# Sixteen batches of attention and experts on one core: PV in two banks, and work moved from VectorE to ScalarE with new orders

## The chip, the cores and the metric

The kernel runs on one core of a Trainium2 chip. The metric is the device time of one execution, in microseconds. A core has TensorE (PE), VectorE (DVE), ScalarE (ACT), GpSimd (POOL) and SyncE (SP); each works through its own queue in order, and they wait for each other by semaphores.

## The reference

```python
def _layernorm(x, axis=-1, eps=1e-05):
    m = jnp.mean(x, axis=axis, keepdims=True)
    v = jnp.var(x, axis=axis, keepdims=True)
    return (x - m) / jnp.sqrt(v + eps)

# attention: x (16, 256, 128), 16 heads of 8
q, k, v = proj(Wq, bq), proj(Wk, bk), proj(Wv, bv)
attn = jnp.einsum('bhld,bhrd->bhlr', q, k) * scale
dist = jnp.clip(jnp.arange(L)[None, :] - jnp.arange(L)[:, None], -64, 8) + 64
rel = jnp.einsum('bhld,lrd->bhlr', q, dist_emb[dist]) * scale
attn = jax.nn.softmax(attn + rel, axis=-1)
out = jnp.einsum('bhlr,bhrd->bhld', attn, v)
out = out.transpose(0, 2, 1, 3).reshape(B, L, H) @ Wo.T + bo

# experts: 8, inner width 64, the best one for each row
logits = x @ gate_w.T
sel, rw = jnp.argmax(logits, -1), jax.nn.sigmoid(jnp.max(logits, -1))
for e in range(8):
    xs = x * (rw * (sel == e))[:, None]
    out = out + ((xs @ w_up[e].T) * jax.nn.silu(xs @ w_gate[e].T)) @ w_down[e].T

x = x + attention(_layernorm(x))
x = x + experts(_layernorm(x))
```

## The kernel before

There are 16 batches of 256 rows (two tiles of 128). The loop body of each engine is a function `step_all` that is written out by hand; it runs for the steps 2 to 14 and works in one step on several batches at once. With `i0` the batch of the step, `m1` and `m2` are the two before it, `i1`, `i2` and `i3` the next three. The code before and after the loop (the first and last part) is written out too. The order of the calls is the order on the engine, and nothing else sets it.

For one batch the work goes as follows. `ln1_stats` and `ln1_aggregate` on VectorE give mean and variance (MV1), `rstd1` on GpSimd one over the deviation (RS1), `norm1` the normalised rows (XNF), and `rows1` on GpSimd cuts them into two f16 parts (XN). `x_turn` transposes them on TensorE, ScalarE copies them to XT, and `project_qk` and `values` project them. ScalarE adds the biases (QKF), GpSimd cuts (QK), and `queries` spreads the queries over the heads' rows by selection matmuls; ScalarE copies each half twice, to QP (with gaps of four, written to HBM as turned_q and read back shifted as R for the relative positions) and to QD (loaded into Z). The scores of 16 heads come in 16 chunks of a bank. They are computed twice: in `max_chunk`, whose maxima VectorE takes (`maxima`, MXR), and, once the maxima M are joined (`max_join` MXC, a transpose on TensorE, `max_cut` MN, `max_scale` M) and loaded into a row of Z by SyncE, in `score_chunk`, which subtracts them and whose exponentials ScalarE writes to PT. Each kind has two PSUM banks (MX and SC), so chunk n waits until chunk n-2 was read. `pv` multiplies PT by the values VS, whose ninth column of ones gives the sums, in two halves of eight heads. `out_turn` (OT), `out_norm` (RD), `out_scale` (ON) and `out_back` (OC) on VectorE normalise and transpose back; `attention` on GpSimd cuts, `project_out` and `attended` give X2.

The second norm goes the same way (ST2, MV2, `rstd2`, `norm2` X2F, `rows2` X2N, `x2_turn`, X2T). `logits`, and four small VectorE operations (LMX, LLT, LIX, LID), choose the expert; `experts` spreads LID over the rows, ScalarE copies EID, `masks` makes eight masks MK, and `rows_mask` multiplies X2T by them (XM) for `gate_up`, 24 matmuls a tile. `gates_scale` multiplies the result by the weight (GUF), `gate_tanh` (GE), `hidden_gate` (GS) and `hidden_product` (HF) follow, GpSimd cuts H (`hidden`), `h_turn` and `turned_h` give HT, `hidden_masks` and `hidden_mask` MH and HM, and `down` and `result` end the batch.

PSUM has eight banks: MX0, MX1, SC0, SC1, PO, BA, BB, BC. Both halves of `pv` are written to PO, so the second waits until VectorE read the first. `values` uses BC. On SyncE's queue the loads for the next batches stand in a row, each behind its wait: in the first part `write_keys`, `write_queries` and `load_r` of batch 2 stand ahead of `load_m` of batch 1. The warm-up matmuls of `WARM_UPS` compute nothing that is used.

## Time and profile before

| | us |
|---|---|
| median of 3 runs | 525.01 |
| lowest, highest | 521.79, 525.81 |
| the profiled execution | 526.83 |
| its span, first to last instruction | 525.0 |

| engine | busy us | share of the span |
|---|---|---|
| TensorE | 436.2 | 83% |
| VectorE | 428.4 | 82% |
| ScalarE | 260.3 | 50% |
| GpSimd | 173.7 | 33% |

A busy TensorE isn't TensorE at its peak, as matmuls overlap and their ends are modelled. The span is cut below by the operation MXC, which VectorE does once per batch. Times in the rows are from the start of the span.

### The profile page before, as it was taken

How to read it: one execution, taken by the hardware profiler on the slowest of the kernel's cores; microseconds unless marked ns; L12 is line 12 of the kernel's file. 1: busy time of each engine (PE TensorE's matmuls, PEld its weight loads, DVE VectorE, ACT ScalarE, POOL GpSimd, SP SyncE). 2: the span in 40 equal slices, each digit the busy share in tenths (PEclk: the TensorE clock that was granted, in tenths of full speed). 3: DMA queues.
4: the chain of work that ended last, by engine and by line, in shares of the span. 5: the costliest groups of instructions: out<-in, count | busy, mean ns of one | idle time of the engine just before them, and what ended most of it. 6: DMA issues, size and time to landing. Idle time of an engine off the chain costs nothing. (4 is left out here: it accounts for less than half of the span.)

```text
span 525.0 us, 19050 instructions
## 1 busy us (share of the span) xinstructions
PE 436.2 (83%) x7990; PEld 369.2 (70%) x7990; DVE 428.4 (82%) x1057; ACT 260.3 (50%) x497; POOL 173.7 (33%) x250
## 2 busy tenths in 40 slices
PE   7878759888979898888979888888889797987766
PEld 3767639686867768676868778676868687786645
DVE  5866627989889888899889898889898898877686
ACT  6541807383744636373736546363837456242610
POOL 4524523343324242333434152423433241120310
PEclk9996988999999999999999999999999999989987
DMA  7210361735362626336352436254363526200000
GB/s 263 62 24 1 104 152 65 193 110 140 100 148 65 172 73 185 83 109 160 105 142 85 137 91 174 73 152 115 105 151 100 151 60 156 64 11 14 2 11 21
DMA packets 56949, 54.17 MB, mean 103 GB/s; under 512 B 7328, under 2 KB 47136, under 8 KB 56736
## 3 DMA queue, kind: packets, MB, share of 16 engines
q1 hardware_dynamic: 46784, 43.78, 29.9%
q10 hardware_dynamic: 10080, 9.18, 6.4%
q8 instruction: 63, 1.03, 0.9%
q14 instruction: 22, 0.18, 0.1%
HBM read 27.71 MB, written 21.10 MB: 93 GB/s over the span
## 5 line engine op out<-in xcount | busy, mean ns | idle before, releaser
L1563 DVE TRANSPOSE_TENSOR_REDUCE MXR<-MX 128x16 f32<-128x512 f32 x256 | 176.3, 703 | 47.5 <-PE MX L505 38.9
L1025 ACT ACTIVATE PT<-SC 128x512 f32<-128x512 f32 x248 | 141.7, 608 | 90.2 <-PE SC L505 87.3
L498 PE MATMUL MX<-Z,K 128*128 128x128 f16 x1056 | 102.1, 222 | 6.7 <-DVE MXR L1563 6.6
L498 PE MATMUL SC<-Z,K 128*128 128x128 f16 x992 | 97.7, 222 | 11.0 <-ACT PT L1025 5.7
L498 PEld LDWEIGHTS MX<-Z,K 128*128 128x128 f16 x1056 | 66.5, 99 | 15.2 <-DVE MXR L1563 11.5
L505 PE MATMUL MX<-R,TZ 128*128 128x64 f16 x1456 | 74.3, 194 | 0.0
L626 PE MATMUL PO<-PT,VS 128*32 128x256 f32 x992 | 60.0, 382 | 16.9 <-DVE OT L1513 15.5
L498 PEld LDWEIGHTS SC<-Z,K 128*128 128x128 f16 x992 | 63.4, 99 | 13.4 <-ACT PT L1025 7.9
L505 PE MATMUL SC<-R,TZ 128*128 128x64 f16 x1360 | 68.9, 193 | 0.0
L505 PEld LDWEIGHTS MX<-R,TZ 128*128 128x128 f16 x1456 | 62.0, 99 | 0.0
L626 PEld LDWEIGHTS PO<-PT,VS 128*32 128x32 f32 x992 | 29.4, 109 | 41.7 <-DVE OT L1513 22.7
L505 PEld LDWEIGHTS SC<-R,TZ 128*128 128x128 f16 x1360 | 57.3, 98 | 0.0
L1711 DVE TENSOR_TENSOR XM<-X2T,MK 128x1024 f16<-128x1024 f16 x64 | 51.1, 839 | 0.4
L484 PE MATMUL BA<-W,XM 128*128 128x128 f16 x248 | 43.4, 220 | 0.4 <-DVE XM L1711 0.2
L485 PE MATMUL BA<-W,XM 128*128 128x128 f16 x248 | 43.2, 219 | 0.0
L486 PE MATMUL BA<-W,XM 128*128 128x128 f16 x248 | 43.2, 219 | 0.0
L1102 ACT ACTIVATE XT<-BB 128x512 f16<-128x512 f16 x12 | 7.2, 597 | 64.5 <-PE BB L651 64.5
L484 PE MATMUL BB<-W,HM 128*128 128x128 f16 x120 | 23.0, 231 | 18.5 <-DVE HM L1588 18.5
L1901 POOL TENSOR_SCALAR OC<-OC 128x256 f16<-128x256 f32 x15 | 6.1, 404 | 86.3 <-DVE OC L1538 86.3
L1913 POOL TENSOR_SCALAR VE<-MV 128x2 f32<-128x2 f32 x16 | 3.5, 218 | 82.5 <-DVE MV L1333 82.5
L1901 POOL TENSOR_SCALAR XN<-XNF 128x256 f16<-128x256 f32 x15 | 16.4, 1093 | 42.0 <-DVE XNF L1338 42.0
L1513 DVE STREAM_TRANSPOSE OT<-PO 128x512 f32<-128x512 f32 x31 | 22.2, 716 | 9.6 <-PE PO L626 9.6
(257 smaller groups left out, 918.3 us busy)
## 6 DMA issues: line engine op xcount, KB each, us to landing
turned_q<-QP SPq DMA_DIRECT2D x28, 512.0 KB, 3.0
R<-turned_q SPq DMA_DIRECT2D x56, 256.0 KB, 4.7
K<-wide_k ACTq DMA_DIRECT2D x14, 384.0 KB, 4.1
Z<-QD ACTq DMA_DIRECT2D x56, 64.0 KB, 3.2
wide_k<-QK SPq DMA_DIRECT2D x14, 192.0 KB, 2.0
XF<-in_x SPq DMA_DIRECT2D x16, 128.0 KB, 2.5
XB<-in_x SPq DMA_DIRECT2D x16, 128.0 KB, 2.3
out<-Y SPq DMA_DIRECT2D x15, 128.0 KB, 3.6
```

Of the source, the lines that this page charges most:

```text
L484: mm(out_ap, stat(0), mov(0), start=start, stop=False, skip_group_check=True)
L485: mm(out_ap, stat(0), mov(1), start=False, stop=False, skip_group_check=True)
L486: return mm(out_ap, stat(1), mov(0), start=False, stop=stop, skip_group_check=True)
L498: last = mm(bank[:, P * g:P * g + P], keys_of, Z[bt.par][:, :, g, QR * lb:QR * lb + QR], start=g == 0, stop=g == NG - 1 and not groups, sk ...
L505: last = mm(outs[:, :, :, q - 8 * lb, :], TZ[:, at:at + P], rel[:, :, :, q, :], start=False, stop=q == groups[-1], skip_group_check=True)
L626: last = mm(pv_bank(bt, half)[32 * j:32 * j + 32, L * gg:L * gg + L], VS[bt.par][:, rt, h, :], PT[:, rt, h, :], start=rt == 0, stop=rt == ...
L1025: copy(PT[:, rt, :, QR * lb:QR * lb + QR], score_bank(bt, n)[:, :].rearrange("p (h l) -> p h l", h=NH), ACT.Exp, scale=SCALE).then_inc(s_e ...
L1102: copy(XT[:, :, :], turned(x_bank(bt)), ACT.Copy).then_inc(s_xt, 1)
L1513: v.transpose(OT[:, 2 * half:2 * half + 2, :, :].rearrange("p g b r -> p (g b r)"), pv_bank(bt, half)[:, :]).then_inc(s_ot, 1)
L1563: v.tensor_reduce(MXR[:, rt, :].rearrange("p (j g b) -> p g j b", j=4, b=8)[:, :, :, lb], MX[n % 2][:, :].rearrange("p (h l) -> p h l", l= ...
L1711: last = v.tensor_tensor(XM[:, s, :, x], X2T[:, s:s + 1, x].to_broadcast([P, NE, P]), MK[:, :, x], ALU.mult)
L1901: g.tensor_scalar(hi, src, 1.0, 0.0, ALU.mult, ALU.add).then_inc(done, 1)
```

## The change

Banks: the second half of `pv` goes to BC (SC0 for the last batch), and `values` to PO (BC for batches 0 and 1). Each waits for what last read its bank.

Moved from VectorE to ScalarE: `values`; `norm1` from batch 4 on; `norm2` and `gates_scale` in the loop. For the norms as scale and bias GpSimd makes -mean/deviation (NM1, NM2), by two small operations more per norm. The 0.5 of the gates' weight moves into RP1. The copy to QD is apart from the one to QP (`queries_short`).

Values' bias: it is no longer added to the values, since the weights of a row add up to one; it goes through Wo once (`bias_of_values`), is added to the output's (`bias_sum`, BO), and `residual` adds BO.

Orders: `max_chunk` 15 and the whole choice of the expert are now in the step before; x_turn stands between the PV halves, `project_qk` between the gate_up tiles; `down`, `x2_turn`, `logits` and `h_turn` come earlier among the chunks; GpSimd cuts the rows of the next batch but two at the end of the step, and then does the residual. In the first part all engines have new orders, and five warm-up matmuls are dropped. In the diff, the first `step_all` is TensorE's, the second GpSimd's; `values`, `norm2` and `gates_scale` are ScalarE's, and `norm1` there has the form of `norm2`.

```diff
-    ("x_turn", 0): 17, ("project_qk", 0): 2, ("queries", 0): 4, ("max_chunk", 1): 5, ("x2_turn", 15): 3, ("logits", 15): 2, ("experts", 15): 2, ("gate_up", 15): 3,
+    ("x_turn", 0): 17, ("project_qk", 0): 2, ("queries", 0): 4, ("x2_turn", 15): 3, ("logits", 15): 2, ("experts", 15): 2, ("gate_up", 15): 3,
...
         def pv_bank(bt, half):
-            return SC[0] if ends(bt) and half == 1 else PO
+            return (SC[0] if ends(bt) else BC) if half == 1 else PO
+
+        def v_bank(bt):
+            return BC if bt.b < 2 else PO
...
             def pv(bt, half):
...
-                if (due := bt.count(2, half)) is not None and not (ends(bt) and half == 1):
-                    pe.wait_ge(s_ot, due)
+                if half == 0:
+                    if bt.by(1).there() and bt.b > 0:
+                        pe.wait_ge(s_v, bt.by(1).count(1, 1))
+                    elif ends(bt):
+                        pe.wait_ge(s_ot, bt.by(-1).count(2, 1))
+                elif bt.by(2).there():
+                    pe.wait_ge(s_qd, bt.by(2).count(2, 2))
+                elif bt.b == NB - 2:
+                    pe.wait_ge(s_ot, bt.by(-1).count(2, 2))
...
+            def bias_of_values():
+                pe.wait_ge(s_rtmp, 9)
+                mm(BB[:, 0:D], BVAL.to_broadcast([P, P]), WF[:, WO:WO + D], start=True,
+                   stop=True).then_inc(s_bo_full, 1)
...
             def step_all(trip, u):
...
                 score_chunk(m1, 14)
-                max_chunk(i0, 15)
                 score_chunk(m1, 15)
...
                 pv(m1, 0)
+                x_turn(i2)
                 pv(m1, 1)
                 values(i1)
-                x_turn(i2)
                 gate_up(m2, 0)
+                project_qk(i2)
                 gate_up(m2, 1)
-                project_qk(i2)
...
+            def values(bt):
...
+                act.wait_ge(s_v_full, bt.count(1, 1))
...
+                copy(VS[bt.par][:, :, :, 0:C],
+                     v_bank(bt)[:, 0:NT * D].rearrange("p (t h c) -> p t h c", t=NT, c=C), ACT.Copy).then_inc(s_v, 1)
+
+            def norm2(bt):
...
+                act.wait_ge(s_rs2, bt.count(3, 3))
+                act.wait_ge(s_x2, bt.count(1, 1))
+                act.wait_ge(s_x2n, bt.by(-1).count(2, 2))
+                for t in range(NT):
+                    copy(X2F[:, t, :], X2[bt.par][:, t, :], ACT.Identity, scale=RS2[:, t, :],
+                         bias=NM2[:, t, :]).then_inc(s_x2f, 1)
+
+            def gates_scale(bt):
...
+                act.wait_ge(s_gu_full, bt.count(1, 1))
...
+                for t in range(NT):
+                    last = copy(GUF[:, t, :, :].rearrange("p a i -> p (a i)"), BA[:, D * t:D * t + D], ACT.Copy,
+                                scale=RP1[:, t:t + 1])
+                last.then_inc(s_guf, 1)
...
-                g.tensor_scalar(VE2[:, :, :], MV2[:, :, 1:2], EPS, None, ALU.add).then_inc(s_rs2, 1)
-                pool.wait_ge(s_rs2, bt.count(2, 1))
-                g.tensor_tensor(RS2[:, :, :], VE2[:, :, :], HALF[:, :, :], ALU.pow).then_inc(s_rs2, 1)
+                g.tensor_scalar(VE2[:, :, 1:2], MV2[:, :, 0:1], -1.0, None, ALU.mult)
+                g.tensor_scalar(VE2[:, :, 0:1], MV2[:, :, 1:2], EPS, None, ALU.add).then_inc(s_rs2, 1)
+                pool.wait_ge(s_rs2, bt.count(3, 1))
+                g.tensor_tensor(RS2[:, :, :], VE2[:, :, 0:1], HALF[:, :, :], ALU.pow).then_inc(s_rs2, 1)
+                pool.wait_ge(s_rs2, bt.count(3, 2))
+                g.tensor_tensor(NM2[:, :, :], VE2[:, :, 1:2], RS2[:, :, :], ALU.mult).then_inc(s_rs2, 1)
...
             def step_all(trip, u):
...
-                rows1(i2)
-                residual(m1)
                 attention(m1)
                 qk(i2)
                 hidden(m2)
                 rstd2(m1)
                 rows2(m1)
-                rstd1(Batch(trip, u + 3))
+                rstd1(i3)
+                rows1(i3)
+                residual(i0)
```

TensorE, around the start of a turn, before: the last score chunk, the expert number's spread (LID), the transpose of the maxima (MXC), and PV (PO<-PT,VS), with the values' projection (BC<-W,XT) behind it.

```order
L498 MATMUL MX<-Z,K 128x128 x4
L505 MATMUL MX<-R,TZ 128x4x4x4 x8
L498 MATMUL SC<-Z,K 128x128 x4
L505 MATMUL SC<-R,TZ 128x4x4x4 x8
L789 MATMUL BB<-I,LID 128x128 x2
L780 MATMUL BA<-I,MXC 128x128
L626 MATMUL PO<-PT,VS 32x256 x32
L484 MATMUL BC<-W,XT 128x128
```

The same place of the changed kernel.

```order
L514 MATMUL MX<-R,TZ 128x4x4x4 x8
L507 MATMUL SC<-Z,K 128x128 x8
L514 MATMUL SC<-R,TZ 128x4x4x4 x8
L814 MATMUL BB<-I,LID 128x128 x2
L805 MATMUL BA<-I,MXC 128x128
L642 MATMUL PO<-PT,VS 32x256 x16
L672 MATMUL BB<-I,XN 128x128 x4
L642 MATMUL BC<-PT,VS 32x256 x16
L493 MATMUL PO<-W,XT 128x128
```

The last maxima chunk stands ahead of both last score chunks, PV is split over two banks with x_turn between, and the values go to PO.

VectorE, from the masked rows to the first maxima of the next batch, before.

```order
L1711 TENSOR_TENSOR XM<-X2T,MK 128x8x128 x2
L1549 TENSOR_TENSOR VS<-BC,BR 128x32x8
L1521 RECIPROCAL RD<-OT 128x32
L1527 TENSOR_TENSOR ON<-OT,RD 128x4x8x8
L1538 STREAM_TRANSPOSE OC<-ON 128x256
L1418 SCALAR_TENSOR_TENSOR GUF<-BA,RP 128x256
L1563 TENSOR_REDUCE MXR<-MX 128x4x4 x2
L1492 SCALAR_TENSOR_TENSOR GS<-GE,GUF 128x128
L1502 SCALAR_TENSOR_TENSOR HF<-GS,GUF 128x128
```

The same place of the changed kernel.

```order
L1803 TENSOR_TENSOR XM<-X2T,MK 128x8x128 x2
L1621 RECIPROCAL RD<-OT 128x32
L1627 TENSOR_TENSOR ON<-OT,RD 128x4x8x8
L1638 STREAM_TRANSPOSE OC<-ON 128x256
L1669 TENSOR_SCALAR MH<-EID,SMALL 128x256 x4
L1655 TENSOR_REDUCE MXR<-MX 128x4x4
L1592 SCALAR_TENSOR_TENSOR GS<-GE,GUF 128x128
L1602 SCALAR_TENSOR_TENSOR HF<-GS,GUF 128x128
L1655 TENSOR_REDUCE MXR<-MX 128x4x4 x2
```

Values and gates are gone, the hidden masks (MH) stand ahead of the chunks, and the product (HF) follows the first maxima, not the second.

ScalarE, among the exponentials (PT<-SC) of a turn, before.

```order
L1118 ACTIVATE HT<-BB 128x512
L1025 ACTIVATE PT<-SC 128x16x32 x5
L1110 ACTIVATE X2T<-BA 128x512
L1025 ACTIVATE PT<-SC 128x16x32 x3
L1171 ACTIVATE REX<-LMX 128x2
```

The same place of the changed kernel.

```order
L1150 ACTIVATE HT<-BB 128x512
L1052 ACTIVATE PT<-SC 128x16x32 x2
L1212 ACTIVATE X2F<-X,NM,RS 128x128 x2
L1052 ACTIVATE PT<-SC 128x16x32
L1092 ACTIVATE QP<-BC 128x4x128
L1052 ACTIVATE PT<-SC 128x16x32
L1100 ACTIVATE QD<-BA 128x512
L1052 ACTIVATE PT<-SC 128x16x32
L1142 ACTIVATE X2T<-BA 128x512
```

The hidden rows' copy is earlier; the second norm and the second half of the queries stand between single exponentials.

## Rows read from the trace of the kernel before

**Rows 1.** The page: busy us, share of the span and instructions of each engine.

```profile
PE 436.2 (83%) x7990; PEld 369.2 (70%) x7990; DVE 428.4 (82%) x1057; ACT 260.3 (50%) x497; POOL 173.7 (33%) x250
```

**Rows 2.** Timeline, VectorE: start, length, engine, line; batches 2 and 15.

```profile
95.86 0.29 DVE L1672 TENSOR_TENSOR MXC<-MXR 128x128 f32<-128x128 f32 x1
...
474.71 0.29 DVE L1672 TENSOR_TENSOR MXC<-MXR 128x128 f32<-128x128 f32 x1
```

**Rows 3.** Table of stages, one turn: length, busy us of each engine, clock, DMA.

```profile
241.70:270.80 29.10, 25.14 (x487) 21.55 (x487) 25.88 (x66) 15.54 (x30) 10.29 (x15) 1.00 0.43 121
```

**Rows 4.** Who TensorE waited for in that turn: total, times, longest.

```profile
PE BB L484 <- DVE HM L1588: 1.2, 1, 1.2
PE PO L626 <- DVE OT L1513: 1.0, 1, 1.0
PE BB L789 <- DVE LID L1664: 0.8, 1, 0.8
```

**Rows 5.** Timeline, TensorE, same turn; idle time before a row in brackets.

```profile
240.55 0.40 PE L505 MATMUL SC<-R,TZ 128*128 128x64 f16 x8
...
242.31 1.93 PE L626 MATMUL PO<-PT,VS 128*32 128x256 f32 x32
245.20 1.93 PE L626 MATMUL PO<-PT,VS 128*32 128x256 f32 x32 [0.96 <-DVE OT L1513]
247.07 0.23 PE L484 MATMUL BC<-W,XT 128*128 128x128 f16 x1
...
247.41 0.39 PE L651 MATMUL BB<-I,XN 128*128 128x128 f16 x4
247.63 0.22 PE L484 MATMUL BA<-W,XM 128*128 128x128 f16 x1
...
251.16 0.39 PE L498 MATMUL MX<-Z,K 128*128 128x128 f16 x4
```

**Rows 6.** Timeline, VectorE, same turn.

```profile
245.06 2.17 DVE L1711 TENSOR_TENSOR XM<-X2T,MK 128x1024 f16<-128x1024 f16 x2
...
247.84 1.25 DVE L1711 TENSOR_TENSOR XM<-X2T,MK 128x1024 f16<-128x1024 f16 x2
...
253.12 0.34 DVE L1492 SCALAR_TENSOR_TENSOR GS<-GE,GUF 128x128 f32<-128x128 f32 x1
253.50 1.46 DVE L1502 SCALAR_TENSOR_TENSOR HF<-GS,GUF 128x128 f32<-128x128 f32 x1
```

**Rows 7.** Timeline, ScalarE, same turn: the last exponential.

```profile
240.99 0.60 ACT L1025 ACTIVATE PT<-SC 128x512 f32<-128x512 f32 x1
```

**Rows 8.** Groups of VectorE, whole span: count, busy us, mean ns, idle before.

```profile
L1338 DVE TENSOR_SCALAR XNF<-XF,MV,RS 128x128 f32<-128x128 f32 x32 | 10.4, 369 | 0.3 <-issue 0.3
...
L1549 DVE TENSOR_TENSOR VS<-BC,BR 128x256 f32<-128x256 f32 x16 | 6.7, 416 | 0.0
L1418 DVE SCALAR_TENSOR_TENSOR GUF<-BA,RP 128x256 f32<-128x256 f32 x15 | 6.4, 424 | 1.7 <-PE BA L486 0.7
```

**Rows 9.** Groups of ScalarE, whole span.

```profile
L1135 ACT ACTIVATE QKF<-BC,SMALL 128x256 f32<-128x256 f32 x24 | 9.9, 461 | 0.0
...
L1194 ACT ACTIVATE GE<-GUF 128x128 f32<-128x128 f32 x15 | 4.6, 309 | 50.9 <-DVE GUF L1418 50.9
```

**Rows 10.** Timeline, GpSimd, same turn.

```profile
253.41 1.41 POOL L1903 TENSOR_TENSOR QK<-QKF,QK 128x640 f16<-128x640 f32 x1
...
258.69 0.71 POOL L1926 TENSOR_TENSOR RS<-VE,HALF 128x2 f32<-128x2 f32 x1
```

**Rows 11.** Timeline of the first part: TensorE, ScalarE.

```profile
40.05 0.63 PE L498 MATMUL MX<-Z,K 128*128 128x128 f16 x4
...
51.94 0.27 PE L484 MATMUL BA<-XT,W 128*128 128x256 f16 x1
...
60.36 1.33 ACT L1065 ACTIVATE QP<-BC 128x512 f16<-128x512 f32 x1
...
76.15 0.61 PE L498 MATMUL SC<-Z,K 128*128 128x128 f16 x4 [5.14 <-DMA Z<-M]
```

More of the change, by code:

```diff
@@ L46 @@
 NQK = 2 * L + P
-NSMALL = 15 + NT * NE
+NSMALL = 16 + NT * NE
 HALF_L = L // 2
@@ L837, in step_all @@
                 max_chunk(i1, 3)
+                queries(i2, 0)
                 score_chunk(i0, 3)
-                queries(i2, 0)
+                h_turn(m2)
                 max_chunk(i1, 4)
@@ L1067, in queries, with queries_short @@
                      ACT.Copy).then_inc(s_qp, 1)
+            def queries_short(bt, half):
+                if not bt.there():
+                    return
                 copy(QD[:, 2 * half:2 * half + 2, :],
@@ L1214, in step_all @@
                 turned_x1(i2)
+                values(i1)
+                qk(i2)
+                gates_scale(m2)
                 gate_tanh(m2)
-                qk(i2)
-                for n in range(4):
-                    exps(i0, n)
+                exps(i0, 0)
+                exps(i0, 1)
+                exps(i0, 2)
                 queries(i2, 0)
+                exps(i0, 3)
+                queries_short(i2, 0)
+                turned_h(m2)
                 exps(i0, 4)
                 exps(i0, 5)
+                norm2(m1)
+                exps(i0, 6)
                 queries(i2, 1)
-                exps(i0, 6)
-                turned_h(m2)
-                for n in range(7, 12):
+                exps(i0, 7)
+                queries_short(i2, 1)
+                exps(i0, 8)
+                turned_x2(m1)
+                for n in range(9, 12):
                     exps(i0, n)
-                turned_x2(m1)
+                weight_tanh(m1)
                 exps(i0, 12)
+                norm1(i3)
+                weight_sum(m1)
                 exps(i0, 13)
@@ L1232, in _ @@
             qk_first()
+            values(x0)
             queries(x0, 0)
@@ L1248, in _ @@
             turned_x1(x2)
-            exps(x0, 0)
-            exps(x0, 1)
-            exps(x0, 2)
+            values(x1)
             qk(x2)
-            for n in range(3, 9):
+            for n in range(0, 3):
                 exps(x0, n)
             queries(x2, 0)
-            exps(x0, 9)
+            exps(x0, 3)
+            queries_short(x2, 0)
+            exps(x0, 4)
             queries(x2, 1)
-            for n in range(10, 16):
+            exps(x0, 5)
+            queries_short(x2, 1)
+            for n in range(6, 16):
                 exps(x0, n)
@@ L1262, in _ @@
             stack_queries(x2)
-            for n in range(0, 4):
-                exps(x1, n)
+            values(x2)
+            exps(x1, 0)
+            exps(x1, 1)
             turned_x1(x3)
-            exps(x1, 4)
-            exps(x1, 5)
+            exps(x1, 2)
+            exps(x1, 3)
             qk(x3)
-            for n in range(6, 10):
+            for n in range(4, 8):
                 exps(x1, n)
             queries(x3, 0)
+            exps(x1, 8)
+            queries_short(x3, 0)
+            exps(x1, 9)
+            queries(x3, 1)
             exps(x1, 10)
-            queries(x3, 1)
+            queries_short(x3, 1)
             exps(x1, 11)
@@ L1276, in _ @@
             exps(x1, 12)
+            weight_tanh(x0)
+            norm1(Batch(0, 4))
+            weight_sum(x0)
             exps(x1, 13)
@@ L1715, in step_all @@
             def step_all(trip, u):
-                i2, i1, i0, m1, m2 = [Batch(trip, u + k) for k in (2, 1, 0, -1, -2)]
-                i3 = Batch(trip, u + 3)
-                logits_less(m2)
-                logits_number(m2)
-                maxima(i0, 15)
-                logits_first(m2)
+                i3, i1, i0, m1, m2 = [Batch(trip, u + k) for k in (3, 1, 0, -1, -2)]
                 max_join(i0)
@@ L1773, in _ @@
             norm1(x1)
-            values(x0)
             for k in range(4):
@@ L1778, in _ @@
             relative_block(4)
-            for n in range(NCH):
+            for n in range(10):
+                maxima(x0, n)
+            ln1_stats(x2)
+            ln1_aggregate(x2)
+            maxima(x0, 10)
+            maxima(x0, 11)
+            relative_block(5)
+            maxima(x0, 12)
+            relative_block(6)
+            norm1(x2)
+            for n in range(13, NCH):
                 maxima(x0, n)
             max_join(x0)
+            maxima(x1, 0)
             max_cut(x0)
             max_scale(x0)
-            relative_block(5)
-            relative_block(6)
-            ln1_stats(x2)
-            ln1_aggregate(x2)
-            maxima(x1, 0)
-            maxima(x1, 1)
-            values(x1)
-            norm1(x2)
-            for n in range(2, NCH):
+            for n in range(1, 5):
+                maxima(x1, n)
+            bias_sum()
+            for n in range(5, NCH):
                 maxima(x1, n)
             max_join(x1)
+            ln1_stats(x3)
+            ln1_aggregate(x3)
             max_cut(x1)
             max_scale(x1)
-            ln1_stats(x3)
+            norm1(x3)
             out_turn(x0, 0)
-            ln1_aggregate(x3)
             out_turn(x0, 1)
```

265 lines of the change are left out of this document (145 added, 120 removed).

## The prediction

> **What bounds the kernel now.** I read the page's busy shares first [rows 1]: TensorE is busy 83% of the span, VectorE 82%, ScalarE 50%, and no engine is full. So the time is made by waits between engines, and the question is how long one turn of the loop takes. The joining of the maxima (MXC, once per batch) marks the turns [rows 2]: from the one of batch 2 at 95.86 to the one of batch 15 at 474.71 there are 13 turns, 378.85 us, 29.14 each. The rest is a first part of 95.9 us and a last part of 50.3 us. One turn, by the table of stages [rows 3]: TensorE 25.14 of 29.10 us, VectorE 25.88, ScalarE 15.54. TensorE's missing 3.96 us are, by the list of waits, 1.2 for the masked hidden rows (HM), 1.0 for the transpose that frees the PV bank (OT), 0.8 for the expert number (LID) [rows 4]; 0.96 is left for smaller ones. I take the start of the last score group of a turn, 240.55, as zero [rows 5]. PV's first half then starts at +1.76, its second at +4.65 after its wait, the gate and up projections at +7.08, and the next batch's first maxima chunk at +10.61. Up to there the turn is a chain TensorE, VectorE, TensorE; from there to +29.1 it is 18.5 us of interleaved chunks.
>
> **Part 1, the first 10.61 us of a turn.** LID is now made before the last maxima, so it is gone as a wait. What is late next is the last exponential: score chunks 14 and 15 stand side by side, an exponential takes 0.6 [rows 7], and it starts some 0.45 after the start of the last score group (240.99 for the exponential against 240.55 for the group). PV can start at +1.2 instead of +1.76. A half lasts 1.87 in issue (245.20 to 247.07 [rows 5]); the halves have a bank each, so the 0.96 goes. With x_turn (0.22) between them the second half ends at 1.2 + 1.87 + 0.22 + 1.87 = 5.15, values (0.34) at 5.5. Does VectorE have the first masked rows (XM) by then? PV's first half lands at 3.13, OT (0.6, what lies between the two XM pairs) to 3.85, XM 1.25 to 5.1: yes, provided that XM takes the 1.25 of its second pair and not the 2.17 of the first [rows 6]. The first pair overlaps GpSimd's cutting of XN and its XBB; both are moved to the end of the turn, so I take 1.25. The masks are made from EID, which ScalarE now writes at about +1.4, behind the last exponential; they have until 3.1, when OT can start, so that wait costs nothing. Gate_up twice and project_qk are 3.4 of issue: 247.63 to 251.16 [rows 5] is 3.53, with a short gap between the two tiles. The second tile comes last and starts at about 7.5; its XM is ready at about 7.1, after OT and XM again behind PV's second half. The first maxima chunk is at 5.5 + 3.4 = +8.9. **Gain 1.7 us a turn.** The values' copy, the scaling of the gates and the shorter queue of VectorE lie beside this chain; ScalarE idles there now.
>
> **Part 2, the chunk phase, 18.5 us.** Taking out its waits, the 1.2 for HM and the 0.9 of smaller ones, leaves 16.4 of work on TensorE. VectorE loses four norm instructions (4 x 0.37 by the row of XNF; X2F has the same form), the values (0.42) and the gates (0.42) per turn [rows 8], 2.3 us, and 0.9 of the XM collision: 25.9 becomes 22.7, so it is no longer the fuller engine. ScalarE gets them: the nearest rows are 0.31 for 128 columns from SBUF and 0.46 for 256 from PSUM [rows 9], so 4 x 0.31 + 0.46 + 2 x 0.31 to 2 x 0.46 = 2.3 to 2.6, and it goes from 15.5 to about 18 per turn. In share that is nothing; in order it is, since the exponentials that free the score banks queue behind these. What is behind what: norm2 waits on ScalarE for NM2, GpSimd's last of now four small operations, with exponential 6 and the second query copy behind it; norm1 stands before exponential 13. Laid out by hand with these durations, maxima 4 end at about +15 and the aggregate at 15.2; GpSimd's four are RS with 0.71 [rows 10] and three shorter ones, 2.1 with the hops (estimate): NM2 at about 17.3, where ScalarE arrives at about 16.8. Half a microsecond of ScalarE's time is lost, part of it reaches TensorE. h_turn waits some 0.3 for the hidden cut behind the QK cut. HM is asked for later than now (down is moved forward by three chunk pairs, but the mask by more, and MH is out of its way before the chunks): 0.2 to 0.4. I put the new waits together at 1.1, with bounds of 0 and the 2.1 that are there now. Phase: 17.5 (16.4 to 18.5). The down move, the queries' and the logits' new places change only the order; their instructions and lengths are the same.
>
> Turn: 8.9 + 17.5 = **26.4 us**, bounds 25.3 and 27.4. Thirteen turns: 343.2 against 378.85, **-35.7** (-50.0 to -22.7).
>
> **Part 3, the first part.** What it waits for now is one chain: the copy of batch 2's turned queries on ScalarE (60.36), their write to HBM, the read back into R, and only behind that on SyncE's queue the row M of batch 1, for which score chunk 0 of batch 1 waits 5.14 us until 76.15 [rows 11]. From copy to score that is 15.8 us. The change makes those queries earlier: batch 1's first maxima chunk (now at 40.05, behind two VectorE waits and five warm-up matmuls that are deleted) can start at about 34.8, x_turn of batch 2 stands after two chunks and not seven, and project_qk after four chunks, at about 39.5 and not 51.94 [rows 11]; the queries follow five chunk pairs earlier. ScalarE gets to the second copy at about 48. 48 + 15.8 = 63.8, that is 12.3 earlier. M itself must be there too; the maxima of batch 1 end some 7 us earlier as well, so it doesn't decide. GpSimd cuts rows of batch 2 ahead of the last relative blocks, which costs those about 1 us (estimate), and they are needed only at chunk 8 of batch 1. Four matmuls of a chunk take 0.63 at 40.05 and 0.39 at 251.16 [rows 5, 11]: TensorE ran slower in that stretch, after its waits; with fewer waits that may get better, by up to 2 us (estimate: 0.2 for each of ten chunks), not counted. Batch 0's values move to ScalarE into an idle spell after its first key and query copies: nothing. The values' bias becomes one matmul and one addition of 128 columns, under 0.5 us in all, beside other work; not hidden it would be 0.5. I take **-12**, bounds -6 (half of the shift lost again in the queues that I walked) and -16.
>
> **Part 4, the last part.** The same two-bank PV for batch 14 takes one wait like the 0.96 [rows 5] off: **-1** (0 to -1.5). The gates stay on VectorE there.
>
> **Sum.** The profiled execution took 526.83 for a span of 525.0; 526.83 - 35.7 - 12 - 1 = 478.1. It stands 1.8 above the median of the runs, 525.01, so in terms of the median 476.3; I give **477**.
>
> **Rivals.**
> *VectorE and GpSimd collide elsewhere* (chance 0.2). The product HF now takes 1.46 where GS of the same shape, just before it, takes 0.34 [rows 6], and it ends with GpSimd's QK cut, 253.41 to 254.82 [rows 10]. In the new order the product stands ahead of maxima 1, not behind it, and TensorE's maxima chunk 3, with the queries behind it, waits for maxima 1. If they still meet, each turn pays about 1.1: 27.4, the upper bound. 526.8 - 22.7 - 12 - 1 - 1.8 = **489**. For it: GpSimd's QK cut depends on OC and QKF, both as much earlier as the product. Against: the product could slip in before that cut begins.
> The Trainium skill (SBUF — State Buffer, Who interferes with whom) says that a VectorE instruction with two SBUF inputs and a GpSimd instruction that reads SBUF exclude each other for a whole instruction, the first one winning. By that rule this rival's stall is a full instruction long and MXC can be shut out too, by the XN cut that now ends the turn; the trace of HF agrees.
>
> *TensorE becomes the only bound* (0.2). All the new waits vanish, a turn is 25.3, and the first part gives 16: 526.8 - 50 - 16 - 1 - 1.8 = **458**. For it: VectorE falls to 22.7. Against: in-order queues of four engines with two banks per kind of chunk seldom run without a gap.
>
> *The turn stays as it is* (0.04). ScalarE's longer queue gives back in the chunks what the two banks save, and the first part's gain is lost in DMA: within 1%, **523**.
>
> *Slower: ScalarE's queue closes a loop* (0.03). After NM2 ScalarE still has two norms, eight exponentials, a query pair, X2T, norm1 and two small ones, about 8 us, before the turn can end at NM2 + 8.5. In my walk NM2 is at 17.3 and that gives 25.8, under 26.4. Now RS is done at 259.40, +18.85 [rows 10]; each microsecond beyond 17.9 costs 13. From +22 on the kernel is slower than before; at 22.5, with the first part still 12 better, a turn of 31 gives 526.8 + 24.2 - 13 - 1.8 = **536**. It would need the hidden cut, which stands ahead on GpSimd, or the aggregate to come 5 us later than in my walk. If NM2 came no earlier than RS does now, plus 0.5, the turn would be 27.9, just beyond the first rival.
>
> **Chances.** Forecast, 469 to 485: 0.5; collision 0.2; TensorE-bound 0.2; as it is 0.04; slower 0.03; the rest lies between these. The range must hold both neighbours with their bounds: 461 to 495. About 1% is what a measurement of this kernel can tell from no change. Faster by more than that: 0.93; within it 0.04; slower 0.03.
>
> **What would show it.** Right: MXC every 26.4 us; no wait of PV for OT; PV's first half 1.2 after the last score group; XM pairs of 1.25 all; the first maxima chunk at +8.9; score chunk 0 of batch 1 near 64. Wrong: HF still over 1 us; X2F on ScalarE behind a GpSimd wait of over 1 us; MXC longer than 0.3; turns longer than 27.4, or a first part that ends later than 90.

## The result and the profile after

The changed kernel takes 498.66 us, the median of 4 runs (497.39 to 499.80), against 523.94 for the kernel before in the same comparison (521.79 to 525.81). The ratio is **0.9518, 95% interval 0.9471 to 0.9566**. The forecast was 477 with a range of 461 to 495: the sign is right, the gain is about half of what was forecast, and the time lies outside the range.

The first part, the thirteen turns and the last part are cut at the same joinings of the maxima as [rows 2], by the table of stages (length; then busy us of TensorE, its weight loads, VectorE, ScalarE, GpSimd; granted clock; DMA share; GB/s). First the kernel after:

```profile
0.00:82.92 82.92, 67.96 (x1105) 55.84 (x1105) 55.77 (x119) 49.44 (x85) 41.31 (x62) 0.98 0.41 117
82.92:445.94 363.02, 320.38 (x6327) 280.88 (x6327) 303.91 (x747) 227.13 (x471) 126.30 (x236) 1.00 0.45 121
445.94:496.50 50.56, 36.07 (x560) 29.10 (x556) 35.11 (x115) 14.21 (x35) 9.04 (x17) 0.89 0.04 12
```

The same table of the kernel before:

```profile
0.00:95.86 95.86, 73.89 (x1120) 60.96 (x1120) 58.46 (x121) 49.49 (x82) 37.68 (x49) 0.91 0.34 98
95.86:474.71 378.85, 326.33 (x6313) 280.21 (x6313) 334.33 (x823) 197.39 (x382) 128.13 (x188) 1.00 0.43 117
474.71:525.00 50.29, 36.02 (x557) 28.00 (x557) 35.58 (x116) 13.39 (x34) 7.84 (x13) 0.90 0.04 12
```

The span lost 28.5 us: 12.9 in the first part, 15.8 in the turns, and the last part is 0.3 longer. The turns were to give 35.7. VectorE shed 30.4 us of work there and ScalarE took on 29.7, so the work did move; the length did not follow it. One turn, beside [rows 3], and who TensorE and ScalarE waited for in it, beside [rows 4] (total, times, longest):

```profile
223.52:251.69 28.17, 24.73 (x487) 21.66 (x487) 23.59 (x58) 17.83 (x38) 9.82 (x20) 1.00 0.46 124
```

```profile
PE SC L507 <- ACT PT L1052: 1.9, 3, 1.0
...
PE MX L507 <- DVE MXR L1655: 1.0, 2, 0.8
...
ACT XNF L1201 <- POOL NM L2008: 0.9, 1, 0.9
...
PE PO L642 <- issue: 0.5, 1, 0.5
```

All three large waits of before (HM, OT, LID) are gone. In their place TensorE waits for exponentials and for maxima: 24.73 of work, 1.9, 1.0 and 0.5 make 28.13 of the turn's 28.17. The turns are not all alike: twelve of the thirteen are 27.94 to 28.17 long, and the last one, in which there is no further batch to prepare, is 25.29 (28.83 before). It alone gives 3.5 of the 15.8. The beginning of this turn on TensorE, beside [rows 5]; the start of the last score group, 224.19, is zero, as in the prediction:

```profile
223.96 0.40 PE L507 MATMUL SC<-Z,K 128*128 128x128 f16 x4 [1.00 <-ACT PT L1052]
224.19 0.40 PE L514 MATMUL SC<-R,TZ 128*128 128x64 f16 x8
...
225.33 1.93 PE L642 MATMUL PO<-PT,VS 128*32 128x256 f32 x32 [0.51 <-issue]
...
227.52 1.93 PE L642 MATMUL BC<-PT,VS 128*32 128x256 f32 x32
...
229.73 0.22 PE L493 MATMUL BA<-W,XM 128*128 128x128 f16 x1
```

VectorE's masked rows in the same stretch, which [rows 6] has at 2.17 and 1.25:

```profile
228.03 1.25 DVE L1803 TENSOR_TENSOR XM<-X2T,MK 128x1024 f16<-128x1024 f16 x2
...
230.16 1.25 DVE L1803 TENSOR_TENSOR XM<-X2T,MK 128x1024 f16<-128x1024 f16 x2
```

PV's halves are at +1.14 and +3.33, gate_up is at +5.54, and the first maxima chunk follows at +8.88 (233.07). So the 10.61 us of before have become 8.9, as forecast, and the miss lies wholly behind it: 28.17 - 8.88 = 19.29 where 17.5 was forecast.

Of the 1.0 for maxima, 0.81 lies at maxima chunk 3, which needs the bank that maxima 1 frees. VectorE just ahead of it, beside the last two of [rows 6]; GpSimd's QK cut of the same moment, beside [rows 10]; and TensorE's chunk:

```profile
232.54 1.45 DVE L1669 TENSOR_SCALAR MH<-EID,SMALL 128x256 f16<-128x256 f16 x4
233.91 0.71 DVE L1655 TRANSPOSE_TENSOR_REDUCE MXR<-MX 128x16 f32<-128x512 f32 x1
234.54 0.24 DVE L1592 SCALAR_TENSOR_TENSOR GS<-GE,GUF 128x128 f32<-128x128 f32 x1
234.82 1.41 DVE L1602 SCALAR_TENSOR_TENSOR HF<-GS,GUF 128x128 f32<-128x128 f32 x1
```

```profile
234.68 1.40 POOL L1993 TENSOR_TENSOR QK<-QKF,QK 128x640 f16<-128x640 f32 x1
```

```profile
236.92 0.40 PE L507 MATMUL MX<-Z,K 128*128 128x128 f16 x4 [0.81 <-DVE MXR L1655]
```

HF (1.41) ends just behind the cut (236.23 against 236.08), maxima 1 stands behind it, and TensorE's chunk waits 0.81. In the last turn the order on VectorE is the same, but there is no QK cut, and HF takes 0.29. The 1.9 for exponentials are three waits: 1.00 ahead of the turn's last score chunk, and 0.26 and 0.60 in the middle, where ScalarE copies queries, QD and HT in a row. The first has this origin on VectorE, GpSimd and ScalarE, at the turn's end:

```profile
247.66 0.44 DVE L1422 BATCH_NORM_STATS2 ST<-XF 128x6 f32<-128x128 f32 x2
...
248.65 0.20 DVE L1433 BATCH_NORM_AGGREGATE MV<-ST 128x2 f32<-128x6 f32 x2
```

```profile
249.60 0.71 POOL L2006 TENSOR_TENSOR RS<-VE,HALF 128x2 f32<-128x2 f32 x1
250.39 0.20 POOL L2008 TENSOR_TENSOR NM<-VE,RS 128x2 f32<-128x2 f32 x1
```

```profile
250.62 0.88 ACT L1201 ACTIVATE XNF<-XF,NM,RS 128x128 f32<-128x128 f32 x2 [0.90 <-POOL NM L2008]
...
251.50 1.05 ACT L1052 ACTIVATE PT<-SC 128x512 f32<-128x512 f32 x2
```

norm1 stands on ScalarE ahead of exponential 13, and its input NM1 is GpSimd's fourth small operation behind an aggregate that VectorE does only after maxima 11. ScalarE has nothing in front of it and waits 0.90; the exponentials behind it free the score banks late.

### The profile page after: what moved, and what is told of

It reads as the page before. It is cut to its first block, busy times and chain, and to the rows that moved or that the text cites. A ratio compares the mean times of both kernels' runs of the same rounds, so it can differ in the third digit from the quotient of the medians.

```text
span 496.5 us, 19125 instructions
## 1 busy us (share of the span) xinstructions
PE 424.4 (85%) x7987; PEld 365.8 (74%) x7987; DVE 394.8 (80%) x979; ACT 290.8 (59%) x589; POOL 176.6 (36%) x314
## 4 chain that ended last, share of the span: by engine, by line
PE 49%; DVE 18%; issue 13%; ACT 10%; POOL 5%; DMA 2%; SPq 1%; DVEq 0%; POOLq 0%; ACTq 0%
DVE MXR L1655 6%; PE MX L507 6%; PE PO L642 5%; ACT PT L1052 5%; PE SC L507 5%; PE BC L642 5%; PE MX L514 4%; PE SC L514 4%; PE BA L493 2%; PE BA L494 2%; PE BA L495 2%; POOL RS L2006 2%; ACT QP L1092 2%; DVE XM L1803 2%; DVE HF L1602 1%
## 5 line engine op out<-in xcount | busy, mean ns | idle before, releaser
L1655 DVE TRANSPOSE_TENSOR_REDUCE MXR<-MX 128x16 f32<-128x512 f32 x256 | 178.4, 706 | 44.2 <-PE MX L514 40.2
L1052 ACT ACTIVATE PT<-SC 128x512 f32<-128x512 f32 x248 | 146.2, 612 | 38.2 <-PE SC L514 37.4
L507 PEld LDWEIGHTS SC<-Z,K 128*128 128x128 f16 x992 | 61.9, 98 | 35.2 <-ACT PT L1052 32.5
L514 PEld LDWEIGHTS MX<-R,TZ 128*128 128x128 f16 x1456 | 60.5, 97 | 0.0
L1803 DVE TENSOR_TENSOR XM<-X2T,MK 128x1024 f16<-128x1024 f16 x64 | 40.1, 667 | 0.4
L642 PE MATMUL PO<-PT,VS 128*32 128x256 f32 x512 | 30.9, 381 | 7.8 <-issue 6.7
L642 PEld LDWEIGHTS PO<-PT,VS 128*32 128x32 f32 x512 | 18.0, 109 | 16.0 <-issue 10.3
L642 PE MATMUL BC<-PT,VS 128*32 128x256 f32 x480 | 29.0, 381 | 0.0
L1092 ACT ACTIVATE QP<-BA 128x512 f16<-128x512 f32 x14 | 18.7, 1336 | 13.7 <-PE BA L566 13.6
L493 PEld LDWEIGHTS BA<-W,XM 128*128 128x128 f16 x248 | 24.3, 98 | 2.4 <-issue 1.7
```

The costliest lines, as they stand in the source:

```text
L493: mm(out_ap, stat(0), mov(0), start=start, stop=False, skip_group_check=True)
L507: last = mm(bank[:, P * g:P * g + P], keys_of, Z[bt.par][:, :, g, QR * lb:QR * lb + QR], start=g == 0, stop=g == NG - 1 and not groups, sk ...
L514: last = mm(outs[:, :, :, q - 8 * lb, :], TZ[:, at:at + P], rel[:, :, :, q, :], start=False, stop=q == groups[-1], skip_group_check=True)
L642: last = mm(pv_bank(bt, half)[32 * j:32 * j + 32, L * gg:L * gg + L], VS[bt.par][:, rt, h, :], PT[:, rt, h, :], start=rt == 0, stop=rt == ...
L1052: copy(PT[:, rt, :, QR * lb:QR * lb + QR], score_bank(bt, n)[:, :].rearrange("p (h l) -> p h l", h=NH), ACT.Exp, scale=SCALE).then_inc(s_e ...
L1092: copy(QP[:, :, 2 * L * half:2 * L * half + 2 * L].rearrange("p a (x z) -> p a x z", z=4)[:, :, :, 0], (BA, BC)[half][:, :].rearrange("p ( ...
```

## The experiments

All ratios are to the kernel before. "Turn" is the distance of two joinings of the maxima (MXC) in the middle of the trace; it is 28.17 in the changed kernel.

**stats_earlier.** On the changed kernel, VectorE does the LN1 statistics and their aggregate two chunks earlier:

```
 maxima(i1, 8)
+ln1_stats(i3)
+ln1_aggregate(i3)
 maxima(i1, 9)
...
-ln1_stats(i3)
 maxima(i1, 11)
-ln1_aggregate(i3)
```

> The changed kernel, in which only VectorE's order in the loop differs: the statistics and the aggregate of the first norm (batch i3) stand right behind maxima 8, in an idle spell of 1.54 us, and no longer behind maxima 10 and 11. In the changed kernel a turn is 28.17 us, ScalarE waits 0.9 us for NM1 ahead of the first norm, exponential 13 stands behind that, and TensorE waits 1.0 us for the exponential. Theory A, the wait for NM1 is what the end of the turn hangs on: NM1 comes some 3 us earlier, the wait is gone, the norm (0.75) fits between exponentials 12 and 13, a turn is 27.2 (27.0 to 27.5), and the kernel is 12 us faster than the changed one, 0.93 of the kernel before. Rival B, it is ScalarE's added work and not the wait (the norm stands ahead of exponential 13 all the same): a turn loses 0.3 at most, 28.17 to 27.9, ratio 0.945 to 0.952. Rival C, the moved statistics push maxima 9 back and TensorE pays for it: 28.2 or more.

Measured: 486.75 us, ratio 0.9285 (0.9257 to 0.9313), turn 27.16. ScalarE's wait for NM1 is gone and TensorE waits less for exponentials:

```profile
PE SC L507 <- ACT PT L1052: 0.9, 2, 0.6
PE MX L507 <- DVE MXR L1655: 0.8, 1, 0.8
```

Two calls in the wrong place of VectorE's queue cost 1.0 us in each turn; the whole kernel is 12 us faster without it.

**product_later.** The product HF behind maxima 2 and no longer ahead of maxima 1:

```
 hidden_gate(m2)
-hidden_product(m2)
 maxima(i1, 1)
 maxima(i1, 2)
+hidden_product(m2)
```

> The changed kernel, in which only the product HF stands behind maxima 2 and not ahead of maxima 1. In the changed kernel HF takes 1.41 us, 234.82 to 236.23, and ends with GpSimd's QK cut (234.68 to 236.08), and TensorE waits 0.8 for maxima 1. Theory A, the two shut each other out of a shared path and the stall is on the chain: HF is 0.3 again, the wait for maxima 1 goes, the queries, the exponential 3 and all behind them come 0.8 earlier, a turn is 27.4 (27.2 to 27.7), ratio to the kernel before about 0.934. Rival B, the chunk phase is bound by ScalarE's row of query copies, hidden copy and norm, or by the end of the turn (NM1), and the 0.8 is waited for there: HF is 0.3 but the turn is 28.0 to 28.2, ratio 0.95.

Measured: 489.64 us, ratio 0.9337 (0.9304 to 0.9370), turn 27.44. The wait for maxima falls from 1.0 to 0.2, and a wait of 0.6 for H takes a part of it.

**both_edits.** The two together.

> The changed kernel with both edits that helped: the first norm's statistics behind maxima 8, and the product HF behind maxima 2. Alone they gave a turn of 27.16 and 27.44 where the changed kernel has 28.17. Theory A, two waits at different places of one chain, so that they add: 28.17 - 1.01 - 0.73 = 26.43, which is the 26.4 of the prediction; ratio to the kernel before about 0.911. Rival, when one goes the other part of the turn is held by ScalarE's queue or by the score banks anyway: turn 27.0 to 27.2, ratio 0.927.

Measured: 480.16 us, ratio 0.9139 (0.9098 to 0.9180), turn 26.42. The two savings, 1.01 and 0.73, add to 1.74, and the turn is shorter by 1.75. The product is short where nothing of GpSimd's lies beside it, and TensorE's waits are few (VectorE; waits of one turn):

```profile
251.74 1.34 DVE L1655 TRANSPOSE_TENSOR_REDUCE MXR<-MX 128x16 f32<-128x512 f32 x2
253.01 0.26 DVE L1602 SCALAR_TENSOR_TENSOR HF<-GS,GUF 128x128 f32<-128x128 f32 x1
```

```profile
PE BB L672 <- POOL H L1993: 0.6, 1, 0.6
PE SC L507 <- ACT PT L1052: 0.3, 1, 0.3
PE PO L642 <- issue: 0.2, 1, 0.2
```

That is the length of turn that was forecast, by moving three calls.

**one_bank_again.** The changed kernel with PV's halves in one bank, as before: the bank functions and TensorE's waits are those of the kernel before, all orders and engines those of the change.

```
 def pv_bank(bt, half):
-    return (SC[0] if ends(bt) else BC) if half == 1 else PO
+    return SC[0] if ends(bt) and half == 1 else PO
...
 def v_bank(bt):
-    return BC if bt.b < 2 else PO
+    return BC
```

> The changed kernel with both halves of PV in one bank again and the values in BC, all orders and the work on ScalarE as in the changed kernel. Theory, as in part 1 of the prediction: PV's second half waits for the transpose of the first, starts 0.7 later (the turning of the rows stands between the halves and covers the rest), and all behind it comes 0.7 later: a turn is 28.9 (28.7 to 29.1), 9 us more than the changed kernel, ratio to the kernel before about 0.97. Rival: the turn hangs on another loop (first norm, ScalarE, exponential 13) that starts over from the maxima, and takes the 0.7 up: turn 28.2, ratio 0.952.

Measured: 508.20 us, ratio 0.9703 (0.9669 to 0.9737), turn 28.82. TensorE waits 0.6 for OT again. In the changed kernel the second bank is worth 0.65 a turn.

**two_banks_alone.** The kernel before with the two-bank scheme and nothing else: the opposite of the diff above, with its waits.

> The kernel before with the two banks for PV alone: second half in BC, values in PO, VectorE still copies the values; no order is changed. Theory of the waits list: the wait of 0.96 us for OT goes from each turn, 29.1 becomes 28.2, ratio 0.975. Rival, the chain is VectorE's: the first masked rows (XM) end at 247.23 in the kernel before, whatever PV does, and the second gate_up tile starts behind the second XM, whose transpose waits for PV's second half only until 247.2, where VectorE is busy with the first XM anyway. Then PV is earlier and gate_up isn't, the wait moves from OT to XM: a turn of 29.0 to 29.1, ratio 1.0 (0.995 to 1.003). I hold the rival for likelier, 0.7.

Measured: 518.27 us, ratio 0.9897 (0.9867 to 0.9928). The turn stays at 29.03, by 0.07 under the 29.10 of before. The wait for OT (1.0) has turned into one for XM, which [rows 4] does not have:

```profile
PE BB L487 <- DVE HM L1599: 1.2, 1, 1.2
PE BA L487 <- DVE XM L1722: 0.9, 2, 0.7
```

VectorE's first XM pair still takes 2.16 beside GpSimd there, and gate_up waits for it. The whole is 1% faster all the same, and that I had not expected. 1.2 us of it are in the first part, whose end moves from 95.86 to 94.70, and 2.4 in the last turn before batch 15, kernel before first and this one second:

```profile
445.88:474.71 28.83, 24.59 (x469) 21.55 (x469) 23.54 (x59) 10.94 (x22) 4.92 (x9) 0.94 0.13 35
```

```profile
444.27:470.72 26.45, 23.02 (x469) 20.10 (x469) 23.46 (x60) 10.99 (x22) 4.94 (x9) 1.00 0.14 38
```

Of the 2.38, 0.9 are the wait for OT, which falls away with no XM wait in its place: in this last turn GpSimd has no XN cut, both XM pairs take 1.25 already, and the two banks alone do shorten it. 1.57 are TensorE's own busy time for the same 469 matmuls: the granted clock is 1.00 of 2.4 GHz in this stretch where it was 0.94. That the removed wait kept the clock up is not shown. The clock differs between executions of one kernel too (0.971 to 0.984 over the span for the kernel before), and in the last part it lies the other way, 0.83 here against the 0.90 of the kernel before, with TensorE 2.60 busier and the part only 0.09 longer:

```profile
470.72:521.10 50.38, 38.62 (x557) 29.39 (x557) 35.45 (x116) 13.47 (x33) 8.00 (x13) 0.83 0.04 12
```

**first_norm_on_vectorE.** norm1 goes back to VectorE, behind the scaling of the maxima, and GpSimd's XN cut goes to the start of the next turn; x_turn stands behind the values.

```
 max_scale(i0)
+norm1(i2)
 masks(m2)
...
 exps(i0, 12)
-norm1(i3)
```

> The changed kernel with the first norm of the loop on VectorE at its old place (behind the scaling of the maxima), its cut on GpSimd at the old place too, and x_turn behind the values as before; the second norm, the values and the gates stay on ScalarE. Theory A (the norm on ScalarE costs a wait for NM1 and its own 0.75 ahead of exponential 13): the wait of 1.0 goes; VectorE has the 0.55 in a spell where it waits for PV, GpSimd's cut is done before the masked rows start, so XM stays at 1.25 a pair; the turning of the rows moves 0.2 onto the path: turn 27.4, ratio 0.934. Rival, the cut of the rows meets XM or the masks again and costs 0.9 on VectorE as in the kernel before: turn 28.2 to 28.4, ratio 0.955.

Measured: 486.28 us, ratio 0.9266 (0.9230 to 0.9302), turn 27.08. It takes VectorE 0.6 a turn and still gains 1.1. stats_earlier leaves norm1 on ScalarE and gains 1.01, so most of this is the late input and not the instruction's own length.

**second_norm_on_vectorE.** norm2 goes back to VectorE, ahead of maxima 7; nothing else.

> The changed kernel with the second norm of the loop on VectorE again, behind the masked hidden rows and ahead of maxima 7. Theory A, it is neutral for the turn: on ScalarE it stands ahead of exponential 6 in a stretch in which TensorE waits for no exponential afterwards until 13, and on VectorE there is 0.2 + 0.2 + 1.5 of waiting right behind it: 28.1 to 28.3, ratio 0.952. Rival, ScalarE's row is what TensorE waits for: 27.4 to 27.6, ratio 0.935. Other rival, VectorE's is: the 0.56 comes onto the path, 28.7, ratio 0.965.

Measured: 497.99 us, ratio 0.9479 (0.9442 to 0.9515), turn 28.18. Neutral. My walk had ScalarE lose half a microsecond there. In the kernel after, NM2 is ready at 241.38, +17.2 where the walk had 17.3, and X2F starts at 241.43 without a wait.

**values_gates_on_vectorE.** Values' copy and the scaling of the gates go back to VectorE, between XM and the hidden masks:

```
 rows_mask(m2, 1)
+values(i1)
 out_norm(m1)
 out_scale(m1)
 out_back(m1)
+gates_scale(m2)
 hidden_masks(m2)
```

> The changed kernel with the copy of the values and the scaling of the gates back on VectorE in the loop, the values behind the second masked rows, the gates behind the back-transpose, as they stood in the kernel before. Theory A, VectorE is on the path between the masked rows and the first maxima (in the changed kernel it goes from XM at 231.3 through to maxima 0 at 233.9 without a gap, and TensorE has maxima chunk 0 ready at 233.7): 0.4 for the values and 0.4 to 0.9 for the gates, which must wait for the second gate_up tile until 233.3, come onto it; turn 29.2 (28.9 to 29.5), ratio 0.975. Rival, VectorE has slack later in the chunks and catches up, since TensorE waits for ScalarE there: turn 28.2 to 28.4, ratio 0.955.

Measured: 528.85 us, ratio 1.0089 (1.0046 to 1.0133), 0.9% slower than the kernel before; the thirteen turns take 393.9, 30.3 each. The direction was expected, the size was not. The two instructions are 0.8 us, and the gates wait 0.3 for the second gate_up tile; together they push the four hidden masks from GpSimd's OC cuts onto its QK cut (VectorE, GpSimd, TensorE):

```profile
245.70 2.79 DVE L1676 TENSOR_SCALAR MH<-EID,SMALL 128x256 f16<-128x256 f16 x4
```

```profile
246.17 0.73 POOL L2000 TENSOR_SCALAR QK<-QKF 128x640 f16<-128x640 f32 x1
246.98 1.44 POOL L2002 TENSOR_TENSOR QK<-QKF,QK 128x640 f16<-128x640 f32 x1
```

```profile
249.18 0.61 PE L507 MATMUL MX<-Z,K 128*128 128x128 f16 x4 [2.58 <-DVE MXR L1662]
```

MH takes 2.79 where it took 1.45. TensorE waits 2.58, and then runs its four matmuls in 0.61 in place of 0.40. A second cost comes on top, the clock. This turn and the next:

```profile
235.52:266.62 31.10, 25.86 (x487) 22.94 (x487) 24.86 (x60) 16.92 (x35) 9.84 (x20) 0.95 0.40 109
266.62:296.32 29.70, 24.45 (x487) 21.58 (x487) 24.61 (x60) 16.93 (x35) 9.85 (x20) 1.00 0.43 116
```

TensorE's waits are the same in both (2.8 for maxima, 2.0 for exponentials, 0.5), and the second has the collision too (MH 2.88). So the moved work and the collision cost 1.5 a turn against the changed kernel's 28.17, and the lower clock another 1.4, in eight of the thirteen turns: an estimate of some 11 of the 31 us that the turns lost. The full-clock turn lies just above the 28.9 to 29.5 that were expected. Why the clock falls in some turns and not in others is open.

**masks_early.** The hidden masks move up to the front of the turn, behind the expert masks, so that GS and HF come earlier:

```
 masks(m2)
+hidden_masks(m2)
 out_turn(m1, 0)
...
 out_back(m1)
-hidden_masks(m2)
```

> The changed kernel, in which only the four hidden masks (MH) stand elsewhere on VectorE: right behind the masks MK, in the 0.67 us in which VectorE waits for PV's first half, and no longer between the back-transpose and maxima 0, where they take 1.45 beside GpSimd's cuts. Theory A: there they take 0.9 to 1.0, the transpose starts 0.3 later, the masked rows still come before gate_up asks for them (now 0.45 of slack), and maxima 0 start as soon as the chunk is there, 233.5 and not 233.9. Then GS ends at 234.4 and the product starts ahead of GpSimd's QK cut (234.68), takes 0.3 and not 1.41: a turn is 27.1 (26.9 to 27.4), ratio 0.928. Rival: GS waits for GE (234.3) and so the product still falls behind the cut's start and stalls: 27.9 to 28.2, ratio 0.95.

Measured: 497.70 us, ratio 0.9478 (0.9442 to 0.9514), turn 28.14. No gain: VectorE now waits for TensorE's first chunk, and the product still meets the cut, which starts at 234.69:

```profile
233.84 0.72 DVE L1655 TRANSPOSE_TENSOR_REDUCE MXR<-MX 128x16 f32<-128x512 f32 x1 [1.18 <-PE MX L514]
234.48 0.26 DVE L1592 SCALAR_TENSOR_TENSOR GS<-GE,GUF 128x128 f32<-128x128 f32 x1
234.77 1.47 DVE L1602 SCALAR_TENSOR_TENSOR HF<-GS,GUF 128x128 f32<-128x128 f32 x1
```

**three_edits.** both_edits and masks_early together.

> The changed kernel with three edits of VectorE's order: the first norm's statistics behind maxima 8, the product behind maxima 2, the hidden masks behind the masks MK. Two of them together gave a turn of 26.42, in which TensorE waits 0.6 for the cut hidden rows (h_turn), 0.3 for an exponential. Theory A: maxima 0 to 2 and the product come 0.4 earlier, and so does h_turn and what follows: turn 26.1 (25.9 to 26.2), ratio 0.904. Rival: the product comes earlier and meets GpSimd's QK cut again, or the score banks take it up: 26.4 or more.

Measured: 478.29 us, ratio 0.9104 (0.9060 to 0.9148), turn 26.38. It has the lowest time of all, but its interval overlaps that of both_edits and its turn is 0.04 shorter: no gain can be told. Of the 0.3 a turn expected almost nothing came, since maxima 0 wait for TensorE (1.18 again).

**four_edits.** three_edits and first_norm_on_vectorE together.

> The same three edits, and the first norm of the loop on VectorE at its old place, its cut at the old place on GpSimd, x_turn behind the values. Theory A: ScalarE has 0.88 less ahead of exponential 13, the transpose of PV's first half is 0.5 later on VectorE, which is just before the masked rows are wanted (x_turn has moved gate_up 0.2 back): turn 25.9 (25.7 to 26.1), ratio 0.90. Rival: norm, masks and hidden masks together (0.55 + 1.1 + 0.95) fill more than the gap, gate_up waits for the masked rows: turn 26.3 to 26.8, ratio 0.915.

Measured: 486.54 us, ratio 0.9264 (0.9232 to 0.9296), turn 27.23: slower than three_edits by 0.85 a turn, while norm1 alone on VectorE had gained 1.1. With the statistics early, that gain is already taken, and the norm, the expert masks and the hidden masks now stand in one row beside GpSimd's XN cut (VectorE, then GpSimd, then TensorE's gate_up). The cut's first instruction takes 1.27 there and 0.41 in masks_early:

```profile
220.15 1.43 DVE L1667 TENSOR_SCALAR MH<-EID,SMALL 128x256 f16<-128x256 f16 x4
```

```profile
219.24 1.27 POOL L1990 TENSOR_SCALAR XN<-XNF 128x256 f16<-128x256 f32 x1 [6.25 <-DVE XNF L1436]
```

```profile
223.53 0.22 PE L493 MATMUL BA<-W,XM 128*128 128x128 f16 x1 [0.53 <-DVE XM L1801]
```

**rows_of_maxima_first.** In the first part, SyncE loads the row M of batch 1 ahead of the read of R for batch 2:

```
 write_queries(x2)
-load_r(x2)
 load_m(x1)
+load_r(x2)
```

> The changed kernel, in which only SyncE's order in the first part differs: the load of batch 1's row of maxima (M into Z) stands ahead of the load of R for batch 2. In the changed kernel M is made at 54.4, the four R loads are issued from 54.08, the four M loads from 55.93, and TensorE waits 2.18 us for M until 64.04. Theory A, the wait is for queue and traffic behind R: M is issued at 54.5 and lands by about 58.5, score chunk 0 of batch 1 starts right after the values at 61.9, 2.1 us earlier; R lands 2.4 later, about 63, before it is needed at 67: the first part is 2 us shorter, ratio 0.948. Rival, batch 2's maxima chunks then wait for R or for the keys, and the end of the first part stays: ratio 0.952.

Measured: 500.32 us, ratio 0.9536 (0.9500 to 0.9571). Score chunk 0 of batch 1 starts at 61.49 and no longer at 64.04, but batch 2's first maxima chunk now waits:

```profile
61.49 0.39 PE L507 MATMUL SC<-Z,K 128*128 128x128 f16 x4
...
67.89 0.59 PE L507 MATMUL MX<-Z,K 128*128 128x128 f16 x4 [4.15 <-DMA Z<-QD]
```

The first part ends at 84.51, 1.6 later than without it. The releaser that the profile names is the loads of QD into Z, which stand on ScalarE's queue and were not moved. The chunk waits for R as well: the last load of R is issued at 58.39 and not 55.40 and takes 9.4 us to land and not 5.6, which is 67.8; the last of QD, issued 0.2 earlier than in the changed kernel, takes 7.9 and not 5.6, which is 67.2. So the loads of R move behind M, and both they and those of QD land late. Why each takes longer is not shown by a run. The 2.55 gained on M are lost again in this wait of 4.15.

## Why the prediction was wrong

**What bounds the kernel: right.** The time is waits between engines. VectorE at 80% and TensorE at 85% are still not full.

**Part 1, the first 10.61 us: right.** In the kernel after, +1.14, +3.33, values at +5.20, gate_up at +5.54 and +8.88 for the first maxima chunk stand against +1.2, +3.3, +5.15, +5.5 and +8.9. Both XM pairs take 1.25, the step on which this rested: two_banks_alone, where the first pair still takes 2.16, removes the OT wait and gains 0.07 a turn. one_bank_again, in which both pairs take 1.25, is 0.65 longer than the changed kernel. So with the collision there the second bank gives next to nothing, and without it 0.65; the last turn of two_banks_alone says the same. That the collision's end alone would have given little was not run. MXC takes 0.44 in most turns, against 0.29 [rows 2]: it runs beside the XN cut, and this is one of the signs of being wrong that the prediction names; TensorE's transpose of it follows without a wait, so it costs nothing there.

**Part 2, the chunk phase: the step that failed.** It is the term "I put the new waits together at 1.1, with bounds of 0 and the 2.1 that are there now". Measured are 1.9 for exponentials and 1.0 for maxima, 2.9 in all, and 16.4 + 2.9 gives the 19.3 that the phase took in a middle turn. The 16.4 of work was right. The term failed in three ways:

- The upper bound was the sum of the waits *before*. That bounds nothing: a new order makes its own waits, in other places.
- The walk followed ScalarE to NM2 and stopped. NM1 is the same chain (statistics, aggregate, GpSimd's four, the norm), and the prediction names norm1's place, ahead of exponential 13, but it never asks when NM1 arrives. It arrives 0.90 late; TensorE then waits 1.00, and stats_earlier shows the price, 1.01 a turn. NM2, on which the 0.5 was spent, costs nothing; neither does HM, put at 0.2 to 0.4.
- The collision of HF with the QK cut was a rival with a chance of 0.2, to be added if it came. It came as described there; moving the product away gives 0.73 a turn (product_later), where about 1.1 was put. The doubt noted against it, that the product could slip in before the cut, fails by little, and masks_early shows why moving it up does not help: GS and HF stand behind maxima 0, which TensorE has not made earlier. The h_turn wait (0.3) is not in the kernel after; it shows as 0.6 only once the product is later.

The Trainium skill (SBUF — State Buffer, Who interferes with whom) says that a VectorE instruction with two SBUF inputs contends with a GpSimd instruction that reads SBUF, and that the one issued second is blocked until the first is done. HF has two such inputs; here the cut starts 0.14 ahead of it, and HF, 0.26 alone and 1.41 beside the cut, ends 0.15 behind it: the trace agrees.

Had both costs been seen, the turn would have been 26.4 + 1.0 + 0.7 = 28.1, and thirteen such turns would have given 13.5 and not 35.7; 15.8 came, as the last turn is shorter. With both taken away on the chip, the turn is 26.42, the length forecast. That the new waits then come to 1.0, against 1.1, is partly luck: they are 0.6 for the hidden cut (0.3 was put), 0.3 for an exponential and 0.2 ahead of PV, and none for NM2 or HM.

**Part 3, the first part: right in size, by the chain named.** -12.9 against -12. The second query copy is at 48.96 (forecast 48) and score chunk 0 at 64.04 (63.8), 15.1 later. rows_of_maxima_first moves chunk 0 to 61.49, so M stood ready and waited behind R on SyncE's queue, as the prediction had it. A part of the gain is the clock, which I had named and not counted: 0.98 of 2.4 GHz in the first part against 0.91, with TensorE busy 67.96 (1105 matmuls) and not 73.89 (1120). How much of the -12.9 it gave is not separated, so the closeness to -12 may be in part luck.

**Part 4, the last part: small miss.** +0.3 where -1 was forecast. The wait for OT did go, and it was 1.9 and not 0.96; but TensorE's waits for the cut rows of the second norm (X2N) grew from 2.8 and 1.8 to 3.3 and 2.6, and one for the cut hidden rows from 0.5 to 1.0. The clock is 0.89 against 0.90.

**The other rivals.** TensorE alone does not bound: even three_edits keeps 1.0 us of listed waits a turn. ScalarE's queue did get a stall from an input made on GpSimd, but through NM1 and not NM2, and for 1.0 us a turn, far from the 31 us turn of that rival.

## What to carry to other kernels

Before an operation is put into another engine's in-order queue, write down when each of its inputs arrives, for every such operation and not only for the first; what norm1 cost here was how late its input came, and not how long it takes. The waits of the old order are no bound for those of the new one. Where short VectorE instructions stand within a microsecond of a GpSimd operation, price the move by the collision as well: 0.8 us of moved work, with the wait, the collision and the lower clock that came with it, made this kernel 30 us slower.
